# A recommendation tower on 8 cores: what paces POOL's first nine gathers

## The chip, the cores and the metric

One Trainium2 chip, all 8 cores, each with 256 of the 2048 rows of the batch and no traffic between them. The metric is the device time in microseconds of the slowest core. A core has TensorE (PE in the profile), VectorE (DVE), ScalarE (ACT), GpSimd (POOL) and SyncE (SP), which here only starts loads, and 16 DMA engines that all its queues share.

## The reference

```python
e = jnp.stack([tbl_0[ids[:, 0]], ..., tbl_39[ids[:, 39]]], axis=1)   # 2048 x 40 x 32
z = jnp.einsum('bke,kef,bkf->bk', e[:, I], W, e[:, J])               # the 780 pairs of fields, a 32x32 W for each
h = jnp.concatenate([z, dense_ctx], axis=1)                          # 2048 x 796
h = jnp.maximum(h @ W_top1 + b_top1, 0.0)                            # 512
h = jnp.maximum(h @ W_top2 + b_top2, 0.0)                            # 256
y = h @ W_top3
```

Twenty of the tables have 1000 or 1250 rows, the other twenty 12500 or 125000. Everything is float32.

## The kernel before, in words

The 40 fields are ten groups of four (`KIND = "HHHGHGGHGG"`). An embedding tile `emb[:, n, :]` holds group n as 4 x 32 partitions by 256 rows.

**Hot groups (H: 0, 1, 2, 4, 7)** hold the small tables and are looked up by matmul. A table is cut into chunks of 128 rows: 8 for each of the first three groups, 10 for the other two, 44 in all, numbered k. For each chunk `one_hots[:, k % 8]` is made from the broadcast ids `hot_idx`, either by VectorE in one `is_equal` (line 838) or by ScalarE in two activations, Abs and then Relu (lines 781 and 785). `look_up` (line 620) then multiplies the chunk of `table` with it, four matmuls at line 629 that show as eight in the trace, and adds one to the semaphore `hot_used`. Groups 0 to 2 go into the three slots of `t_ps`, groups 4 and 7 into `turn_bank`; ScalarE copies a finished group to `emb` (line 766).

**Cold groups (G: 3, 5, 6, 8, 9)** hold the large tables. POOL fetches them by indirect DMA (line 593), 8 gathers for a group (32 rows of the batch for each of its four fields), 40 in all; the text counts them as j from 0 to 39, so that gathers 0 to 7 are group 3 and gathers 8 to 15 group 5. When the eight of a group have landed, VectorE turns them into `emb` (line 863).

**Pairs.** The 780 pairs are 50 units. `fill_two` (line 656) multiplies embeddings with `w_sb` into two slots of `t_ps` (line 642), VectorE multiplies each unit with the other embeddings into a ring of six `prod` buffers (the product, line 855, which adds one to `p_ready`), and `drain_units` (line 684) sums over the dimension into `z_ps` (line 690). ScalarE copies `z_ps` to `z` (line 791), and the layers follow (lines 719, 734, 740).

**Order of the work.** All engines run in the order of one list, `ORDERED`, which a planner (class `Plan`, line 225) writes at build time. It keeps a clock of its own for TensorE, VectorE and ScalarE from assumed lengths (lines 184 to 190: `ONE_HOT` for a one-hot on VectorE, `ONE_HOT_ACT` on ScalarE, and so on, in units that are not the chip's) and assumed landings of loads and gathers. `next_one_hot` (line 256) gives each chunk to the engine that would have it ready first; `one_hots_before` (line 277) puts one-hots and turns into VectorE's order; `choose` (line 351) picks TensorE's next step. Each engine executes its share strictly in that order.

**POOL's order** (lines 583 to 600): it adds base rows to the ids, then for each j it may wait for `p_ready` (`GATHER_PACE`, line 469: how many products the planner sees finished by a time that grows by 4.2 per gather), issues the gather and clears the buffer `pause` (128 x 480, read by nobody), which spaces the gathers. In this kernel the pace is 0 up to gather 13, 2 at gather 14, 3, 5, 6 and 8 at gathers 15 to 18, and a wait is issued only where the number changes.

**Loads** (line 580) are issued by SyncE in one queue: ids, and for each hot group its broadcast ids and its table, with pieces of the weights between them, 12.55 MB in all.

Of the kernel before, what the change touches and what calls it, by code (L numbers as in the profile page):

```python
# [38 lines left out]
CHUNK_AT = [sum(CHUNKS[:g]) for g in range(HOT_GROUPS + 1)]  # L39
# [120 lines left out]
FIRST_GROUPS = T_RING  # L160
# [17 lines left out]

LATER_HALF = 0.9

PAUSE = 480
TRANSPOSE = 1.0

FILL, FILL_HALVES, DRAIN, MATMUL = 2.5, 4.6, 2.35, 1.0
# [2 lines left out]
FILL_DELAY = 0.6  # L187
LOOK_UP = 1.2
LENGTHS = {"look_up": LOOK_UP, "drain_units": DRAIN, "fill_two": 0.0, "layer1": 0.0}
ONE_HOT, ONE_HOT_ACT, PRODUCT, COPY, COPY2 = 1.95, 5.2, 2.75, 1.1, 1.6  # L190


def load_order():
# [31 lines left out]
class Plan:  # L225
# [30 lines left out]
    def next_one_hot(self):  # L256

        ready = LANDS["hot_ids", CHUNK_OF[len(self.one_hots)][0]]
        k = len(self.one_hots) - HOT_RING
        if k >= 0:  # L260
            if k >= len(self.looked_up):
                return None
            ready = max(ready, self.looked_up[k])
        return min((max(self.dve, ready) + ONE_HOT, "dve"), (max(self.act, ready) + ONE_HOT_ACT, "act"))

    def cold_at(self):

        return max(self.dve, self.gathered_at(self.cold)) + TRANSPOSE

# [7 lines left out]
    def one_hots_before(self, time, want=math.inf):  # L277


        while self.cold < COLD_GROUPS and (self.gathered_at(self.cold) <= self.dve or self.cold_at() <= time < math.inf):  # L280
            made = self.next_one_hot() if len(self.one_hots) < min(CHUNK_AT[-1], want) else None
            if made and made[0] + TRANSPOSE <= self.cold_at():
                break
# [182 lines left out]

GATHER_PACE = []
for _j in range(GATHERS * COLD_GROUPS):  # L470
    _before = PLAN.dve_done[:PLAN.done_before_turn[COLD_AT[_j // GATHERS]]]
    _time = START + GATHER_EVERY * _j - GATHER_BEHIND
    GATHER_PACE.append(len([time for time, what in _before if what == "product" and time <= _time]))


def tower(nc, ids, hot_ids, consts, hot_tables, dense_w, tables, weights, w1, w2, out):
    with ExitStack() as ctx:
        def sb(name, shape, dt=F32):
            return ctx.enter_context(nc.sbuf_tensor(name, shape, dt))
# [4 lines left out]
        def sem(name):  # L484
            return ctx.enter_context(nc.semaphore(name))
# [20 lines left out]
        blank2 = sb("blank2", [P, 1])  # L506
        pause = sb("pause", [P, PAUSE])

# [26 lines left out]
        hot_used = sem("hot_used")  # L535
# [4 lines left out]
        paused = sem("paused")  # L540
# [17 lines left out]
        @block.sync  # L558
        def _(sp):
            def load(what, i):  # L560
                own = slice(TABLE_AT[i], TABLE_AT[min(i + 1, HOT_GROUPS)]) if what == "table" else None
                if what == "first":
                    sp.dma_start(first[:, :], ids).then_inc(idx_loaded, 16)
                elif what == "hot_ids":
                    sp.dma_start(hot_idx[:, i, :], hot_ids[i:i + 1, :].broadcast_to([P, PER * ROWS])).then_inc(hot_loaded[i], 16)
                elif what == "table":
                    sp.dma_start(table[:, own], hot_tables[:, own]).then_inc(table_loaded[i], 16)
                elif what == "consts":
                    sp.dma_start(consts_sb[:, :], consts).then_inc(consts_loaded, 16)
                elif what == "weights":  # L570
                    first_col = PIECE_ENDS[i - 1] if i else 0
                    sp.dma_start(w_sb[:, first_col:PIECE_ENDS[i]], weights[:, first_col:PIECE_ENDS[i]]).then_inc(w_loaded[i], 16)
                elif what == "dense":
                    sp.dma_start(dense_sb[:, :], dense_w).then_inc(dense_loaded, 16)
                elif what == "w1":
                    sp.dma_start(w1_sb[:, :, :], w1).then_inc(w1_loaded, 16)
                else:
                    sp.dma_start(w2_sb[:, :, :], w2).then_inc(w2_loaded, 16)

            for what, i, _ in LOADS:  # L580
                load(what, i)

        @block.gpsimd
        def _(pool):
            pool.wait_ge(idx_loaded, 16)
            nc.gpsimd.tensor_tensor(rows[:, :], first[:, 0:BASES], first[:, BASES:NUMBERS], ALU.add).then_inc(rows_ready, 1)
            pool.wait_ge(rows_ready, 1)
            for i in range(COLD_GROUPS):
                for t in range(GATHERS):
                    j = GATHERS * i + t  # L590
                    if GATHER_PACE[j] and GATHER_PACE[j] != GATHER_PACE[j - 1]:
                        pool.wait_ge(p_ready, GATHER_PACE[j])
                    nc.gpsimd.indirect_dma_start(  # L593
                        gathered[:, i, t, :], None, tables[i],
                        bass.IndirectOffsetOnAxis(ap=rows[:, j:j + 1], axis=0),
                    ).then_inc(gather_done[i], 16)
                    done = nc.gpsimd.memset(pause[:, :], 0.0)  # L597
                    if j:
                        done._wait_ge(paused, j)
                    done.then_inc(paused, 1)  # L600

        @block.tensor
        def _(pe):
# [374 lines left out]
```

## Time and profile before

| | us |
|---|---|
| median of 3 runs (lowest, highest) | 120.48 (119.96, 120.58) |
| the profiled execution's own time | 120.63 |
| its span on the slowest core (core 2) | 119.1 |
| spans of the other cores | 117.3 to 118.3 |
| PE busy | 106.9 |
| DVE busy | 85.9 |
| POOL busy | 62.8 |
| ACT busy | 47.5 |
| 50 products, line 855 | 58.1 (mean 1.216) |
| 27 one-hots on DVE, line 838 | 25.3 (mean 1.001) |
| 40 gathers, line 593 | 41.4 (mean 1.034) |
| 40 clearings, line 597 | 21.0 (mean 0.525) |

The span runs from the first to the last instruction of a core; the time also has what lies around it. Times in the text are microseconds from the span's start on core 2, unless another core is named. A busy share is an average over stages, so the stages have to be read one at a time. Matmuls are pipelined, and their ends are modelled. The granted clock of TensorE is 1.00, its upper level of 2.4 GHz, on all cores.

### The profile page before, as it was taken

The numbers are of one execution on the slowest core, as the hardware profiler recorded it, in microseconds if no ns is written. First come the engines' busy times: TensorE is split into PE (matmuls) and PEld (weight loads), VectorE is DVE, ScalarE is ACT, GpSimd is POOL, SyncE is SP. The second block draws the span as 40 slices with busy tenths as digits, with TensorE's granted clock in tenths as the row PEclk, the third lists the DMA queues.
The fourth block names the chain that finished last, engine by engine and source line by source line (L and its number), as shares of the span: only waits on it lengthen the run. The fifth ranks groups of instructions, "written<-read, shape, count | busy, mean of one in ns | idle before, by whom it ended". The sixth has DMA issues, their size and how long they took to land.

```text
span 119.1 us, 2497 instructions; the slowest of 8 cores (117.3 to 119.1 us)
## 1 busy us (share of the span) xinstructions
PE 106.9 (90%) x1060; PEld 55.2 (46%) x1060; DVE 85.9 (72%) x85; ACT 47.5 (40%) x55; POOL 62.8 (53%) x85
## 2 busy tenths in 40 slices
PE   4938876768999878999999999999999999999993
PEld 3825221225463234554543554543344453588870
DVE  0079999977999579897798989888998987000200
ACT  4077533959999499993820000003000001200212
POOL 0698998988578985878888688730000000000000
DMA  1799999999999982100000000000000000000000
GB/s 47 195 326 338 355 268 233 308 320 395 284 286 325 285 297 98 21 11 6 11 11 11 8 9 17 11 6 0 6 0 0 0 0 6 0 0 0 0 0 0
DMA packets 3917, 13.37 MB, mean 112 GB/s; under 512 B 1073, under 2 KB 1842, under 8 KB 3522
## 3 DMA queue, kind: packets, MB, share of 16 engines
q1 hardware_dynamic: 2624, 12.55, 32.9%
q0 software_dynamic: 1280, 0.66, 3.7%
q8 instruction: 8, 0.13, 0.4%
q14 instruction: 3, 0.02, 0.1%
q10 hardware_dynamic: 2, 0.00, 0.0%
HBM read 13.21 MB, written 0.00 MB: 111 GB/s over the span
## 4 chain that ended last, share of the span: by engine, by line
PE 72%; DMA 14%; issue 5%; DVE 5%; ACT 1%; POOL 1%; SPq 1%; POOLq 0%
PE t_ps L642 23%; PE z_ps L690 16%; PE t_ps L629 11%; DMA gathered<-tbl,rows 8%; PE turn_bank L719 7%; PE t_ps L719 6%; DMA table<-hot_tables 6%; PE turn_bank L629 3%; DVE prod L855 3%; PE t_ps L734 3%; DVE one_hots L838 1%; PE t_ps L740 1%; PE z_ps L699 1%; POOL gathered L593 1%; POOL pause L597 0%
## 5 line engine op out<-in xcount | busy, mean ns | idle before, releaser
L855 DVE TENSOR_TENSOR prod<-t_ps,emb 128x1024 f32<-128x1024 f32 x50 | 58.1, 1216 | 6.4 <-PE t_ps L642 6.1
L593 POOL DMA_INDIRECT gathered<-tbl,rows x40 | 41.4, 1034 | 13.1 <-issue 6.7
L642 PE MATMUL t_ps<-emb,w_sb 32*128 32x256 f32 (+1 forms) x400 | 35.7, 400 | 2.5 <-ACT emb L766 1.6
L642 PEld LDWEIGHTS t_ps<-emb,w_sb 32*128 32x128 f32 (+1 forms) x400 | 23.4, 184 | 17.7 <-issue 11.4
L838 DVE TENSOR_SCALAR one_hots<-hot_idx,first 128x1024 f32<-128x1024 int32 x27 | 25.3, 1001 | 5.3 <-DMA hot_idx<-hot_ids 5.3
L690 PE MATMUL z_ps<-prod,consts_sb 128*32 128x512 f32 x192 | 24.8, 600 | 0.0
L597 POOL MEMSET pause<- 128x480 f32 x40 | 21.0, 525 | 0.0
L781 ACT ACTIVATE one_hots<-hot_idx,first 128x1024 f32<-128x1024 int32 x17 | 19.4, 1139 | 3.7 <-DMA hot_idx<-hot_ids 3.7
L785 ACT ACTIVATE one_hots<-one_hots,first 128x1024 f32<-128x1024 f32 x17 | 19.5, 1150 | 0.6
L791 ACT COPY z<-z_ps 128x512 f32<-128x512 f32 (+1 forms) x4 | 2.1, 532 | 42.4 <-PE z_ps L690 40.3
L629 PE MATMUL t_ps<-one_hots,table 128*32 128x256 f32 x192 | 13.3, 386 | 5.6 <-issue 3.6
L629 PE MATMUL turn_bank<-one_hots,table 128*32 128x256 f32 x160 | 12.1, 387 | 0.4 <-issue 0.3
L629 PEld LDWEIGHTS t_ps<-one_hots,table 128*32 128x32 f32 x192 | 5.0, 109 | 13.7 <-issue 8.4
L870 DVE TENSOR_SCALAR h<-t_ps,consts_sb 128x256 f32<-128x256 f32 x2 | 0.9, 480 | 11.9 <-PE t_ps L719 11.9
L719 PE MATMUL turn_bank<-z,w_sb 128*128 128x256 f32 x28 | 8.5, 409 | 0.0
L690 PEld LDWEIGHTS z_ps<-prod,consts_sb 128*32 128x32 f32 x192 | 4.7, 108 | 7.8 <-issue 4.9
L719 PEld LDWEIGHTS turn_bank<-z,w_sb 128*128 128x128 f32 x28 | 4.7, 189 | 6.6 <-issue 6.3
L629 PEld LDWEIGHTS turn_bank<-one_hots,table 128*32 128x32 f32 x160 | 3.9, 108 | 8.1 <-issue 6.4
L719 PE MATMUL t_ps<-z,w_sb 128*128 128x256 f32 x28 | 6.9, 386 | 0.0
L719 PEld LDWEIGHTS t_ps<-z,w_sb 128*128 128x128 f32 x28 | 5.2, 190 | 1.4 <-issue 0.7
L608 PE MATMUL z_ps<-blank 128*128 128x256 f32 x8 | 3.1, 528 | 1.6 <-DVE blank L874 1.6
L863 DVE STREAM_TRANSPOSE emb<-gathered 128x256 f32<-128x256 f32 x5 | 2.2, 437 | 2.7 <-DMA gathered<-tbl,rows 2.7
(28 smaller groups left out, 29.1 us busy)
## 6 DMA issues: line engine op xcount, KB each, us to landing
hot_idx<-hot_ids SPq DMA_DIRECT2D x5, 512.0 KB, 5.2
w_sb<-w SPq DMA_DIRECT2D x1, 1792.0 KB
w_sb<-weights SPq DMA_DIRECT2D x1, 1664.0 KB
table<-hot_tables SPq DMA_DIRECT2D x3, 512.0 KB, 6.9
w_sb<-weights SPq DMA_DIRECT2D x1, 1536.0 KB
table<-hot_tables SPq DMA_DIRECT2D x2, 640.0 KB
w_sb<-weights SPq DMA_DIRECT2D x1, 896.0 KB
gathered<-tbl,rows POOLq DMA_INDIRECT x40
```

Source lines behind the costliest of these rows:

```text
L593: nc.gpsimd.indirect_dma_start(gathered[:, i, t, :], None, tables[i], bass.IndirectOffsetOnAxis(ap=rows[:, j:j + 1], axis=0),).then_inc(ga ...
L597: done = nc.gpsimd.memset(pause[:, :], 0.0)
L608: nc.tensor.matmul(half, blank[:, 0:P], blank[:, :], start=True, stop=True)
L629: last = nc.tensor.matmul(into[DIM * q:DIM * (q + 1), :], table[:, col:col + DIM], one_hots[:, k % HOT_RING, q, :], start=(n < FIRST_GROUP ...
L642: return nc.tensor.matmul(t_ps[:, s % T_RING, j, :], w_sb[rows, col:col + P], emb[rows, f // PER, :], start=True, stop=True)
L690: last = nc.tensor.matmul(z_ps[DIM * c:DIM * (c + 1), :, :], sel[:, r, :], prod[:, (u + c // 2) % PROD_RING, 2 * (c % 2):2 * (c % 2) + 2, ...
L719: done = nc.tensor.matmul(h1_ps[m], *pair, start=((k, m) == FIRST_LATE), stop=((k, m) == LAST_OF_QUARTER[m]), skip_group_check=True)
L734: last = nc.tensor.matmul(t_ps[:, s2 % T_RING, 2 * m, :], w2_sb[:, k, P * m:P * (m + 1)], h1[:, k, :], start=(k == 0), stop=(k == M1 - 1))
L781: done = nc.scalar.activation(here, hot_idx[:, g, :], ACT.Abs, bias=row_number[:, c:c + 1], scale=-1.0)
L785: done = nc.scalar.activation(here, here, ACT.Relu, bias=one, scale=-1.0)
L838: done = nc.vector.tensor_scalar(one_hots[:, k % HOT_RING, :, :].rearrange("p q b -> p (q b)"), hot_idx[:, g, :], row_number[:, c:c + 1], ...
L855: done = nc.vector.tensor_tensor(result, first, second.broadcast_to([P, 2, 2, ROWS]), ALU.mult)
```

## The change

Gathers 1 to 8 wait, each, for a number of look-ups: `int(3.3 * j) - 2`, which is 1, 4, 7, 11, 14, 17, 21 and 24. The clearings behind gathers 0 to 7 go; from gather 8 on a clearing follows each gather as before. Two lengths of the planner change with it: a one-hot on VectorE counts 1.75 for the first 24 chunks and 2.2 for the other 20, in place of 1.95 for all. As the planner reads these, `ORDERED` and `GATHER_PACE` can change as well.

```diff
--- before.py
+++ after.py
@@ -178,7 +178,9 @@
 
 LATER_HALF = 0.9
 
+
 PAUSE = 480
+PACED_BY_LOOK_UPS, LOOK_UPS_EACH, LOOK_UPS_LESS = 9, 3.3, 2
 TRANSPOSE = 1.0
 
 FILL, FILL_HALVES, DRAIN, MATMUL = 2.5, 4.6, 2.35, 1.0
@@ -187,7 +189,7 @@
 FILL_DELAY = 0.6
 LOOK_UP = 1.2
 LENGTHS = {"look_up": LOOK_UP, "drain_units": DRAIN, "fill_two": 0.0, "layer1": 0.0}
-ONE_HOT, ONE_HOT_ACT, PRODUCT, COPY, COPY2 = 1.95, 5.2, 2.75, 1.1, 1.6
+ONE_HOT, ONE_HOT_LATER, ONE_HOT_ACT, PRODUCT, COPY, COPY2 = 1.75, 2.2, 5.2, 2.75, 1.1, 1.6
 
 
 def load_order():
@@ -261,7 +263,8 @@
             if k >= len(self.looked_up):
                 return None
             ready = max(ready, self.looked_up[k])
-        return min((max(self.dve, ready) + ONE_HOT, "dve"), (max(self.act, ready) + ONE_HOT_ACT, "act"))
+        length = ONE_HOT if len(self.one_hots) < CHUNK_AT[FIRST_GROUPS] else ONE_HOT_LATER
+        return min((max(self.dve, ready) + length, "dve"), (max(self.act, ready) + ONE_HOT_ACT, "act"))
 
     def cold_at(self):
 
@@ -466,6 +469,7 @@
 
 
 
+assert int(LOOK_UPS_EACH * (PACED_BY_LOOK_UPS - 1)) - LOOK_UPS_LESS <= CHUNK_AT[FIRST_GROUPS]
 GATHER_PACE = []
 for _j in range(GATHERS * COLD_GROUPS):
     _before = PLAN.dve_done[:PLAN.done_before_turn[COLD_AT[_j // GATHERS]]]
@@ -588,16 +592,19 @@
             for i in range(COLD_GROUPS):
                 for t in range(GATHERS):
                     j = GATHERS * i + t
+                    if 0 < j < PACED_BY_LOOK_UPS:
+                        pool.wait_ge(hot_used, int(LOOK_UPS_EACH * j) - LOOK_UPS_LESS)
                     if GATHER_PACE[j] and GATHER_PACE[j] != GATHER_PACE[j - 1]:
                         pool.wait_ge(p_ready, GATHER_PACE[j])
                     nc.gpsimd.indirect_dma_start(
                         gathered[:, i, t, :], None, tables[i],
                         bass.IndirectOffsetOnAxis(ap=rows[:, j:j + 1], axis=0),
                     ).then_inc(gather_done[i], 16)
-                    done = nc.gpsimd.memset(pause[:, :], 0.0)
-                    if j:
-                        done._wait_ge(paused, j)
-                    done.then_inc(paused, 1)
+                    if j >= PACED_BY_LOOK_UPS - 1:
+                        done = nc.gpsimd.memset(pause[:, :], 0.0)
+                        if j >= PACED_BY_LOOK_UPS:
+                            done._wait_ge(paused, j + 1 - PACED_BY_LOOK_UPS)
+                        done.then_inc(paused, 1)
 
         @block.tensor
         def _(pe):
```

## Rows read from the trace of the kernel before

**Rows 1.** Page, part 4: the chain that ended last, by engine.

```profile
PE 72%; DMA 14%; issue 5%; DVE 5%; ACT 1%; POOL 1%; SPq 1%; POOLq 0%
```

**Rows 2.** Timeline, VectorE: start us, us, line, operation, out<-in, count.

```profile
6.75 18.68 DVE L838 TENSOR_SCALAR one_hots<-hot_idx,first 128x1024 f32<-128x1024 int32 x20 [5.29 <-DMA hot_idx<-hot_ids]
...
9.65 0.73 DVE L838 TENSOR_SCALAR one_hots<-hot_idx,first 128x1024 f32<-128x1024 int32 x1
...
10.31 1.30 DVE L838 TENSOR_SCALAR one_hots<-hot_idx,first 128x1024 f32<-128x1024 int32 x1
...
11.53 1.96 DVE L838 TENSOR_SCALAR one_hots<-hot_idx,first 128x1024 f32<-128x1024 int32 x2
```

**Rows 3.** Timeline, POOL (in brackets: idle before, and its releaser).

```profile
9.35 1.20 POOL L593 DMA_INDIRECT gathered<-tbl,rows  x1 [0.17 <-issue]
...
10.55 0.51 POOL L597 MEMSET pause<- 128x480 f32 x1
...
16.86 1.20 POOL L593 DMA_INDIRECT gathered<-tbl,rows  x1 [0.17 <-issue]
...
18.74 1.20 POOL L593 DMA_INDIRECT gathered<-tbl,rows  x1 [0.17 <-issue]
...
36.54 0.95 POOL L593 DMA_INDIRECT gathered<-tbl,rows  x1 [0.16 <-issue]
...
37.49 0.51 POOL L597 MEMSET pause<- 128x480 f32 x1
...
38.30 1.07 POOL L593 DMA_INDIRECT gathered<-tbl,rows  x1 [0.30 <-issue]
```

**Rows 4.** Timeline, TensorE: look-ups of the first three groups.

```profile
8.96 2.37 PE L629 MATMUL t_ps<-one_hots,table 128*32 128x256 f32 x40 [1.89 <-DMA table<-hot_tables]
...
24.82 1.07 PE L629 MATMUL t_ps<-one_hots,table 128*32 128x256 f32 x16 [0.38 <-issue]
```

**Rows 5.** Chain in order of time, 29 to 46: start us, us, what.

```profile
30.27 0.72 issue
...
32.61 9.86 DMA gathered<-tbl,rows
...
42.95 1.65 DVE one_hots L838 x2
```

**Rows 6.** Timeline, VectorE, 26 to 43.

```profile
26.07 0.45 DVE L863 STREAM_TRANSPOSE emb<-gathered 128x256 f32<-128x256 f32 x1 [0.65 <-DMA gathered<-tbl,rows]
...
30.40 2.36 DVE L855 TENSOR_TENSOR prod<-t_ps,emb 128x1024 f32<-128x1024 f32 x2 [0.18 <-PE t_ps L642]
...
37.45 2.99 DVE L838 TENSOR_SCALAR one_hots<-hot_idx,first 128x1024 f32<-128x1024 int32 x3
...
42.50 0.45 DVE L863 STREAM_TRANSPOSE emb<-gathered 128x256 f32<-128x256 f32 x1 [2.07 <-DMA gathered<-tbl,rows]
```

**Rows 7.** Windows: busy us (instructions) by engine, granted clock, DMA share, GB/s.

```profile
30.00:42.50 12.50, 11.62 (x145) 5.35 (x141) 10.09 (x10) 10.56 (x12) 9.72 (x13) 1.00 1.01 293
...
42.50:46.00 3.50, 2.67 (x36) 1.04 (x32) 3.50 (x5) 3.44 (x4) 2.60 (x4) 1.00 0.68 244
...
46.00:60.00 14.00, 14.00 (x176) 6.93 (x172) 11.94 (x12) 10.69 (x11) 11.42 (x15) 1.00 0.08 16
```

**Rows 8.** Cores: spans; POOL and VectorE timelines of cores 3 and 6.

```profile
core 2: 119.1 us, clock 1.000
...
core 6: 117.3 us, clock 1.000
...
32.85 0.95 POOL L593 DMA_INDIRECT gathered<-tbl,rows  x1 [0.16 <-issue]
...
41.09 0.45 DVE L863 STREAM_TRANSPOSE emb<-gathered 128x256 f32<-128x256 f32 x1 [0.42 <-DMA gathered<-tbl,rows]
...
32.69 0.95 POOL L593 DMA_INDIRECT gathered<-tbl,rows  x1 [0.17 <-issue]
...
40.43 0.43 DVE L863 STREAM_TRANSPOSE emb<-gathered 128x256 f32<-128x256 f32 x1
```


## The prediction

> **What bounds the kernel now.** I started with the chain of waits on the page [rows 1]: TensorE carries 72% of it, but 14% is DMA, and most of that is one piece of 9.86 us, a gather [rows 5]. The timeline of VectorE [rows 2] shows what the change aims at. Two one-hots made side by side take different times: the one at 9.65 hands over to the next at 10.31, 0.66 us later; the one that begins at 10.31 holds until the next at 11.53, 1.22 (the look-up stage repeats this pattern, 20 one-hots in 18.68 us, 0.93 each). POOL's timeline [rows 3] says why: its clearing of `pause` ran from 10.55 to 11.06, inside the long one. So a clearing of 0.51 costs VectorE 1.22 - 0.66 = 0.56. VectorE paces the look-ups: TensorE does five of them (40 matmuls, eight a look-up) in 2.37 and then idles [rows 4].
>
> The chain drawn in order of time [rows 5] shows what comes after. Gather 15 (counting from 0; the last of the second cold group, line 593) is issued at 32.61, because gather 14 had waited for the second product. It lands 9.86 later, and VectorE, idle 2.07 us, turns group 5 at 42.50 [rows 6]. VectorE works in order, so product 8 stands behind this turn. From there to the end TensorE and VectorE work without a gap of note; TensorE is busy in every microsecond of 46 to 60 [rows 7]. So **the end follows the turn of group 5**. The cores agree [rows 8]: on core 6 the turn comes at 40.43, with no wait, and its span is 117.3; on core 2 it comes at 42.50 and the span is 119.1.
>
> **The change, part by part.** *Removed: eight clearings (gathers 0 to 7).* The first was over before VectorE began, so seven fall in the look-up stage. Of the first 24 chunks VectorE makes 19 today (and one more for the next group, hence the 20); with the new `ONE_HOT` I followed the planner's rules and get 20, the other 4 on ScalarE. Twenty at 0.66 from 6.75 end at about 20.0; ScalarE's pair per chunk does not end later. Look-up 23 then ends near 21.0, two look-ups of 0.43 (2.37 / 5 less the pipeline's start) behind the last one-hot, against 25.89 today [rows 4]. That is **4.9 us won** in this stage.
>
> *Added: a wait ahead of gathers 1 to 8.* They want 1, 4, 7, 11, 14, 17, 21 and 24 look-ups. Behind each wait POOL's whole queue stands, and nothing else uses that queue but gathers. Gather 8 wants all 24, so it can't leave before 21.0 plus what a start costs after a wait. That cost is in [rows 5]: the product releases POOL, then 0.72 of issue from 30.27, and gather 14 starts at 30.99. So 21.8 at the earliest; **today it starts at 18.74** [rows 3]. The faster look-ups don't make up for the condition.
>
> The gap between two gathers without a clearing is nowhere in the trace. Today it is 0.68 (0.51 of clearing and 0.17), and 0.81 where a wait that is long met stands in it (36.54 + 0.95 = 37.49, clearing to 38.00, gather at 38.30 with 0.30 of issue) [rows 3]. An engine whose queue had run ahead of the gather would have hidden this 0.13, so I read 0.81 as the time that POOL needs from the end of one gather to the next, clearing or not; it also fits the 0.72 behind a wait that is not met. The bounds are 0.17 and 0.81; I take **0.81**, the row that is nearest to the new form (a wait between two gathers). A gather itself took 1.20 beside one-hots and 0.95 beside products [rows 3].
>
> The sum at 0.81: look-up 0 ends at 9.4 to 9.6, gather 1 starts at 10.35. Gathers 2 to 6 follow at 1.20 + 0.81 = 2.01: 20.4 for gather 6. The one-hots are over, so 0.95 + 0.81 twice: gather 7 at 22.2, gather 8 at 23.9. From there clearings return: seven steps of 1.63 and two waits of 0.13 (planner's pace, by hand: gather 13 gets a wait for two products, the others keep theirs) give gather 15 at 35.6, **3.0 later** than 32.61. At 0.17 the look-ups decide instead: 21.8 + 11.4 + 0.26 = 33.5, 0.9 later. In both, the 1.4 us that gather 14 waits for a product today is used up.
>
> *Landing.* Loads keep the DMA engines busy (share 1.01) to 42.5, and 0.68 of the time behind it [rows 7]. Gather 15 needs 9.86 on core 2 and, from 32.85 to 41.09, 8.24 on core 3 [rows 8]. At 35.6 it meets the end of the loads, so the old 9.86 is the upper end and 8.24 the lower: it lands between 43.8 and 45.5, **middle 44.6, 2.1 us later** than 42.50.
>
> *Gather 7 and group 3.* It starts at 22.2 in place of 16.86 and its group lands at perhaps 29 to 31 (26.07 today [rows 6]). Product 2 began at 30.40 today and would begin between that and 33 (the turn, then 1.5 to 2 of TensorE's fill). VectorE's last one-hots ahead of the turn end at 40.44 today [rows 6]; even 2.6 later they stay hidden behind gather 15. The 4.9 us won ahead of it run into this same wait: products 0 and 1 come early, and then VectorE stands for group 3.
>
> *Planner.* By hand again: the first pair of products comes ahead of the turn of group 3, chunk (3,1) goes to ScalarE, the drain of unit 6 behind the last look-up of group 4. Still two one-hots lie between the turn of group 5 and product 8 (1.65 [rows 5]). All of this lies ahead of the turn, under gather 15: nothing. If that cover went, the moved drain would cost its own 1.0 at most. Behind the turn one chunk (4,2) moves from VectorE to ScalarE and the same units follow: between -0.3 and +0.3, taken as nothing.
>
> The sum against the profiled execution (120.63, span 119.1): +2.1 gives 122.7. The median of the runs shown is 120.48, 0.15 below it, so 122.6.
>
> *The port.* The trace has a gather beside one-hots at 1.20, 0.25 above the undisturbed one, and ending 0.24 behind a boundary between two one-hots (10.55 against 10.31) [rows 2, 3]. The Trainium skill, "SBUF — State Buffer", on the doors into SBUF, says that VectorE in a two-port mode and GpSimd lock each other out of a shared pair for a whole instruction, and that a gather's descriptors can't be written meanwhile. The trace agrees for the clearing; by the page a gather could wait longer than 0.25 once no clearing parts the one-hots, and that is the last rival below, which is priced from rows.
>
> **The rivals.** *Short gaps* (0.17 to 0.3): gather 15 starts at 33.5 and lands between 41.7 and 43.4, middle 42.6: about 120.6, between 119.7 and 121.4. For it: no row shows a gap without a clearing. Against it: the 0.13 that a met wait adds.
>
> *Faster: the landing does not follow the issue.* Fewer gathers in the queues while the tables load could let the weights in sooner, and gather 15 could find emptier engines. The point from which this decides is a flight under about 7 us at a start of 33.5 (under 5 at 35.6). Then the turn comes when VectorE is ready, as on core 6 today, and the span goes to about 117.5: 119.0 us. For it: core 6 turned group 5 without waiting, 7.74 behind the issue [rows 8], and three other cores did the like. Against it: the share stays at 1.01 to 42.5, and the bytes are the same.
>
> *No effect*: group 5 lands at 42.5 whatever the issue, because the slowest engine has a backlog; 120.5. I count it with the short gaps.
>
> *The one-hots starve the gathers.* Were gather 1 held until the last one-hot at 20.0, the others would follow 0.95 + 0.81 apart: gather 8 at 32.3, gather 15 at 44.0, the turn near 53, about 131 us. Against it: the gathers of today pass two boundaries of one-hots and take them at once.
>
> **How the numbers follow.** Long gaps 0.56 (122.6, from 121.3 to 123.9: landing 1.3 to 3.0 later and 0.3 on each side). Short gaps or no effect 0.27. Faster 0.14. Starved 0.03. About 0.5% (0.6 us) is what a measurement can tell here from no change: 119.9 to 121.1. Faster takes 0.14 and 0.02 of the short gaps; slower takes 0.56, 0.03 and 0.03 of the short gaps; 0.22 is left for no difference. From 119.5 to 123.8 all but about 0.18 is held: some two thirds of the faster case, the upper edge of the long gaps and starvation lie outside. The likeliest case alone has 121.3 to 123.9.
>
> **What would show it.** Right: one-hots 0.66 apart from 6.75 to 20; the last look-up of `t_ps` near 21; gather 8 at 22 to 24 and gather 15 at 33 to 36, with issue or a look-up ahead of gathers 1 to 8 and no product ahead of 14; VectorE idle 3 us or more ahead of the second turn, on every core; from that turn to the end the same 76.6 us as today. Wrong: a gap below 0.3 between two waiting gathers; gather 15 starting before 33; a flight below 7 us; a turn of group 5 that follows a one-hot at once; or a stretch behind the turn that is a microsecond shorter, which would mean that ScalarE's early chunks were worth something after all.

## The result and the profile after

The kernel after takes 123.34 us (median of 4 runs, 122.85 at the lowest) against 120.53 for the kernel before on the same chip: a ratio of 1.022, 95% interval 1.017 to 1.028. The change makes it slower by about 2.7 us. Here and below a median is of all executions (one of these four took 134.2), a ratio leaves the disturbed ones out, and three profiles fell in disturbed ones (lower counts, no waits, clearings from gather 15) and are read only roughly. The profiled execution took 123.58 with a span of 122.0, on core 3. Core 4 is the quickest; the clock is no longer 1.000 on any core.

The cores of the kernel after:

```profile
core 3: 122.0 us, clock 0.958
core 4: 118.3 us, clock 0.986
```

The page of the kernel after; its line numbers are 7 above those of before (one-hot 845, gather 599, clearing 604, turn 870):

```profile
PE 72%; DMA 13%; ACT 9%; issue 3%; SPq 1%; DVE 0%; POOL 0%
...
L599 POOL DMA_INDIRECT gathered<-tbl,rows x40 | 40.2, 1005 | 19.2 <-PE t_ps L636 11.5
...
L845 DVE TENSOR_SCALAR one_hots<-hot_idx,first 128x1024 f32<-128x1024 int32 x26 | 18.7, 779 | 8.7 <-DMA hot_idx<-hot_ids 8.6
...
L604 POOL MEMSET pause<- 128x480 f32 x32 | 16.9, 529 | 0.0
```

The removal did what it was to do. One-hots on VectorE cost 18.7 us in place of 25.3, and a mean of 0.78 in place of 1.00. POOL now idles 11.5 us for look-ups. So 6.6 us of VectorE's work are gone and the kernel is slower: the question is which wait took their place.

Timeline of VectorE on core 3, kernel after (start, length, what, idle before and its releaser):

```profile
7.24 4.07 DVE L845 TENSOR_SCALAR one_hots<-hot_idx,first 128x1024 f32<-128x1024 int32 x6 [5.79 <-DMA hot_idx<-hot_ids]
12.06 9.69 DVE L845 TENSOR_SCALAR one_hots<-hot_idx,first 128x1024 f32<-128x1024 int32 x14 [0.75 <-DMA hot_idx<-hot_ids]
...
27.11 2.36 DVE L862 TENSOR_TENSOR prod<-t_ps,emb 128x1024 f32<-128x1024 f32 x2 [2.53 <-issue]
30.92 0.45 DVE L870 STREAM_TRANSPOSE emb<-gathered 128x256 f32<-128x256 f32 x1 [1.45 <-DMA gathered<-tbl,rows]
33.84 2.36 DVE L862 TENSOR_TENSOR prod<-t_ps,emb 128x1024 f32<-128x1024 f32 x2 [2.48 <-PE t_ps L649]
...
42.01 1.41 DVE L845 TENSOR_SCALAR one_hots<-hot_idx,first 128x1024 f32<-128x1024 int32 x2
44.85 0.45 DVE L870 STREAM_TRANSPOSE emb<-gathered 128x256 f32<-128x256 f32 x1 [1.43 <-DMA gathered<-tbl,rows]
```

Fourteen one-hots in 9.69 are 0.69 each, where twenty in 18.68 were 0.93 [rows 2]. But the turn of group 3 comes at 30.92 (26.07 before), product 2 at 33.84 (30.40), and the turn of group 5 at 44.85 (42.50 on the slowest core before) [rows 6]. It still waits for the landing of gather 15, 1.43 us here. Over the eight cores that turn moved from 40.4 to 42.5 (mean 41.2) to 41.6 to 44.9 (mean 43.3); the stretch from it to the end went from 76.3 to 77.3 to 76.4 to 77.2, unchanged. So what the change costs lies ahead of the turn of group 5.

POOL on core 3, kernel after: gathers 6, 7, 8 and 15.

```profile
21.82 0.94 POOL L599 DMA_INDIRECT gathered<-tbl,rows  x1 [1.48 <-PE t_ps L636]
23.03 0.94 POOL L599 DMA_INDIRECT gathered<-tbl,rows  x1 [0.27 <-issue]
25.95 0.94 POOL L599 DMA_INDIRECT gathered<-tbl,rows  x1 [1.98 <-PE t_ps L636]
...
37.34 0.95 POOL L599 DMA_INDIRECT gathered<-tbl,rows  x1 [0.16 <-issue]
```

Gather 8 leaves at 25.95, where it left at 18.74 [rows 3], and it waited 1.98 for look-up 23. The gap ahead of gather 7, where a wait but no clearing stands between two gathers, is 0.27. From gather 8 the clearings pace the rest: 11.39 us to gather 15.

TensorE on core 3, kernel after: the look-ups of the first three groups, the first fill, and the second, behind the turn of group 3.

```profile
9.77 7.50 PE L636 MATMUL t_ps<-one_hots,table 128*32 128x256 f32 x104 [2.11 <-DMA table<-hot_tables]
...
23.64 1.50 PE L636 MATMUL t_ps<-one_hots,table 128*32 128x256 f32 x24 [1.83 <-ACT one_hots L792]
25.94 1.15 PE L649 MATMUL t_ps<-emb,w_sb 32*128 32x256 f32 x16 [0.80 <-ACT emb L773]
...
31.73 2.09 PE L649 MATMUL t_ps<-emb,w_sb 32*128 32x256 f32 x16 [3.22 <-DVE emb L870]
```

The same sixteen matmuls take 1.15 at 25.94 and 2.09 at 31.73, behind 3.22 us of idle time. Three windows of core 3 say why (the third number from the right is the granted clock, then DMA share and GB/s):

```profile
9.00:15.00 6.00, 5.23 (x68) 3.27 (x72) 5.25 (x9) 2.75 (x3) 2.09 (x2) 0.72 1.00 312
...
30.00:35.00 5.00, 3.27 (x26) 1.75 (x28) 1.60 (x3) 4.94 (x6) 4.50 (x7) 0.53 1.00 248
35.00:40.00 5.00, 5.00 (x46) 3.16 (x48) 3.82 (x5) 4.90 (x6) 4.50 (x8) 0.79 1.03 296
```

From 30 to 35 the granted clock is 0.53, nearly all of it the lower level of 1.2 GHz; before, it was 1.00 throughout.

The chain of waits of the kernel after, in order of time (core 3), where it leaves the first look-ups:

```profile
21.87 1.16 issue
23.03 7.87 DMA gathered<-tbl,rows
30.92 0.46 DVE emb L870
31.37 0.35 issue
31.73 2.09 PE t_ps L649 x16
```

The chain now goes through gather 7 and group 3, and then through TensorE, without a gap until 58.50; behind that it passes through ScalarE's one-hots (ACT has 9% of the chain on the page, and had 1% before [rows 1]). Before, it went through gather 15 [rows 5]. That is a second theory, and the experiments had to part the two.

### The profile page after: what moved, and what is told of

Its sections match the earlier page's. It is cut to its first block, busy times and chain, and to the rows that moved or that the text cites. A ratio compares the mean times of both kernels' runs of the same rounds, so it can differ in the third digit from the quotient of the medians.

```text
span 122.0 us, 2499 instructions; the slowest of 8 cores (118.3 to 122.0 us)
## 1 busy us (share of the span) xinstructions
PE 108.5 (89%) x1060; PEld 59.7 (49%) x1060; DVE 79.3 (65%) x84; ACT 49.7 (41%) x57; POOL 57.5 (47%) x77
## 3 DMA queue, kind: packets, MB, share of 16 engines
q1 hardware_dynamic: 2624, 12.55, 33.9%
## 4 chain that ended last, share of the span: by engine, by line
PE 72%; DMA 13%; ACT 9%; issue 3%; SPq 1%; DVE 0%; POOL 0%
PE t_ps L649 25%; PE z_ps L697 17%; PE t_ps L636 7%; PE turn_bank L636 7%; DMA gathered<-tbl,rows 6%; DMA table<-hot_tables 6%; PE t_ps L726 6%; PE turn_bank L726 6%; ACT one_hots L792 4%; ACT one_hots L788 4%; PE t_ps L741 3%; PE t_ps L747 1%; PE z_ps L706 1%; ACT z L798 0%; ACT z_ps L802 0%
## 5 line engine op out<-in xcount | busy, mean ns | idle before, releaser
L862 DVE TENSOR_TENSOR prod<-t_ps,emb 128x1024 f32<-128x1024 f32 x50 | 57.9, 1216 | 12.7 <-PE t_ps L649 7.2
L599 POOL DMA_INDIRECT gathered<-tbl,rows x40 | 40.2, 1005 | 19.2 <-PE t_ps L636 11.5
L649 PE MATMUL t_ps<-emb,w_sb 32*128 32x256 f32 (+1 forms) x400 | 37.3, 421 | 4.6 <-DVE emb L870 3.2
L649 PEld LDWEIGHTS t_ps<-emb,w_sb 32*128 32x128 f32 (+1 forms) x400 | 24.8, 195 | 22.1 <-issue 14.6
L845 DVE TENSOR_SCALAR one_hots<-hot_idx,first 128x1024 f32<-128x1024 int32 x26 | 18.7, 779 | 8.7 <-DMA hot_idx<-hot_ids 8.6
L788 ACT ACTIVATE one_hots<-hot_idx,first 128x1024 f32<-128x1024 int32 x18 | 20.5, 1138 | 4.2 <-DMA hot_idx<-hot_ids 4.2
L792 ACT ACTIVATE one_hots<-one_hots,first 128x1024 f32<-128x1024 f32 x18 | 20.7, 1149 | 0.6
L604 POOL MEMSET pause<- 128x480 f32 x32 | 16.9, 529 | 0.0
L636 PEld LDWEIGHTS t_ps<-one_hots,table 128*32 128x32 f32 x192 | 7.2, 121 | 10.2 <-ACT one_hots L792 3.4
L615 PE MATMUL z_ps<-blank 128*128 128x256 f32 x8 | 3.7, 609 | 1.6 <-DVE blank L881 1.6
L773 ACT COPY emb<-t_ps 128x256 f32<-128x256 f32 x3 | 1.1, 373 | 8.2 <-PE t_ps L636 8.2
## 6 DMA issues: line engine op xcount, KB each, us to landing
table<-hot_tables SPq DMA_DIRECT2D x2, 640.0 KB, 18.9
```

Of the source, the lines that this page charges most:

```text
L599: nc.gpsimd.indirect_dma_start(gathered[:, i, t, :], None, tables[i], bass.IndirectOffsetOnAxis(ap=rows[:, j:j + 1], axis=0),).then_inc(ga ...
L615: nc.tensor.matmul(half, blank[:, 0:P], blank[:, :], start=True, stop=True)
L636: last = nc.tensor.matmul(into[DIM * q:DIM * (q + 1), :], table[:, col:col + DIM], one_hots[:, k % HOT_RING, q, :], start=(n < FIRST_GROUP ...
L649: return nc.tensor.matmul(t_ps[:, s % T_RING, j, :], w_sb[rows, col:col + P], emb[rows, f // PER, :], start=True, stop=True)
L788: done = nc.scalar.activation(here, hot_idx[:, g, :], ACT.Abs, bias=row_number[:, c:c + 1], scale=-1.0)
L792: done = nc.scalar.activation(here, here, ACT.Relu, bias=one, scale=-1.0)
```

## The experiments

Two theories. **T1**, the forecast's: the end follows the landing of gather 15, which is late because gather 8 waits for all 24 look-ups. **T2**, from the chain above: group 3 is late, TensorE idles for it and comes back at the lower clock, and all behind moves. Beside them stands the planner's new order as a suspect of its own. In the table, times are of the profiled execution, mean over the eight cores; the ratio is to the kernel before on the same chip, with its 95% interval. Where no interval stands, the times scattered too much for one.

| run | gather 8 | turn of group 3 | gather 15 | turn of group 5 | median us | ratio |
|---|---|---|---|---|---|---|
| before | 18.9 | 26.2 | 32.9 | 41.2 | 120.53 | 1 |
| after | 23.5 | 29.7 | 35.2 | 43.3 | 123.34 | 1.022 (1.017, 1.028) |
| after, again | 23.4 | 29.4 | 35.0 | 43.3 | 123.31 | 1.018 (1.008, 1.028) |
| waits, old order | 24.7 | 29.7 | 36.6 | 45.0 | 125.79 | 1.040 (1.033, 1.048) |
| new order alone | 18.9 | 30.9 | 35.2 | 43.2 | 123.32 | 1.015 (1.005, 1.025) |
| all clearings back | 26.4 | 31.4 | 37.8 | 45.4 | 126.45 | none |
| lower counts | 21.5 | 29.1 | 34.1 | 42.7 | 123.98 | 1.015 (1.009, 1.021) |
| blanks in the gap | 23.1 | 29.4 | 35.3 | 44.1 | 124.93 | none |
| no waits, no clearings | 15.0 | 31.1 | 35.3 | 43.5 | 127.71 | 1.058 (1.051, 1.064) |
| clearings from gather 15 | 23.6 | 29.4 | 34.9 | 43.1 | 125.52 | none |
| counts moved by one | 21.6 | 28.4 | 33.6 | 42.5 | 122.67 | 1.013 (1.008, 1.019) |
| counts moved by two | 19.4 | 27.2 | 31.7 | 40.5 | 120.92 | 1.002 (0.998, 1.006) |
| the same, gather 8 waits for 24 | 23.2 | 27.3 | 34.8 | 43.2 | 124.57 | 1.033 (1.027, 1.039) |
| counts moved by three | 18.0 | 26.9 | 31.8 | 40.4 | 120.38 | 0.992 (0.988, 0.996) |

The time goes with the turn of group 5, though less with its mean in the table than with the turn of the latest core, since the slowest core makes the time. The latest turn is at 41.7 (counts moved by three) to 49.8 (no waits), and 42.5 both before and with the counts moved by two; the time of a profiled execution lies 78.1 to 80.4 above its latest turn in all fourteen profiles. Gather 8 waiting for 24 costs something more behind the turn, which is taken up below.

### The waits with the old order

```diff
-ONE_HOT, ONE_HOT_LATER, ... = 1.75, 2.2, ...
+ONE_HOT, ONE_HOT_LATER, ... = 1.95, 1.95, ...
```

> The waits and the missing clearings of the change, with both planner lengths put back to 1.95, so that the order of the work is that of before. Theory (the end follows the landing of gather 15, and the waits delay its issue): gather 8 starts at 21 to 25 on each core as in the changed kernel, gather 15 at 34 to 37, the turn of group 5 at 42 to 45, and the time is 1.5 to 3.5 us above before (ratio 1.013 to 1.029). Rival (the new order of the work costs the time): within 0.5% of before.

1.040, above the range of the theory (1.029 at most) and far from its rival. The waits without the new order cost twice what the whole change costs. With the old order the turn of group 3 stands ahead of products 0 and 1, so VectorE waits for a late group 3 with products ready behind it, and product 2 begins at 33.5 to 36.0 (30.9 to 33.8 in the kernel after). VectorE on core 1:

```profile
43.83 2.98 DVE L845 TENSOR_SCALAR one_hots<-hot_idx,first 128x1024 f32<-128x1024 int32 x3
46.73 0.43 DVE L870 STREAM_TRANSPOSE emb<-gathered 128x256 f32<-128x256 f32 x1
```

The turn of group 5 at 46.73 follows a one-hot without idle time, and so it does on all eight cores. In this kernel it is VectorE's own work, made late by group 3, and not the landing of gather 15 that the turn waits for. The end still follows the turn (76.9 to 77.5 from it), but the theory's second half does not hold here.

### The new order alone

```diff
-ONE_HOT, ONE_HOT_ACT, ... = 1.95, ...
+ONE_HOT, ONE_HOT_LATER, ONE_HOT_ACT, ... = 1.75, 2.2, ...
```

This is the kernel before, all clearings and no look-up waits, with the planner's two lengths.

> Only the planner's two lengths of the change (1.75 and 2.2), with no waits on look-ups and all 40 clearings. Theory: gather 15 starts near 32.6 to 33.5 as before, the turn of group 5 comes at 40.4 to 42.6, and the time is within 0.6 us of before (ratio 0.995 to 1.005). Rival (the new order costs the time): 1.5 to 3 us above before, with a gap behind the turn of group 5 where TensorE waits for ScalarE's one-hots.

1.015 (1.005 to 1.025). The theory, no effect within 0.5%, missed; the rival had the size, but not the place. VectorE on core 0, then gather 13 on POOL:

```profile
28.01 2.36 DVE L856 TENSOR_TENSOR prod<-t_ps,emb 128x1024 f32<-128x1024 f32 x2 [2.00 <-issue]
30.29 0.43 DVE L864 STREAM_TRANSPOSE emb<-gathered 128x256 f32<-128x256 f32 x1
32.25 4.62 DVE L856 TENSOR_TENSOR prod<-t_ps,emb 128x1024 f32<-128x1024 f32 x4 [1.53 <-issue]
```

```profile
31.14 0.95 POOL L594 DMA_INDIRECT gathered<-tbl,rows  x1 [2.83 <-DVE prod L856]
```

Group 3 had landed long before: the turn at 30.29 waits for nothing but its place behind two products, which wait for look-ups that the clearings make late. POOL's pace then holds gather 13 for these two products (the last row, 2.83 idle), and gather 15 leaves at 34.4 to 36.6. So this loss too reaches the end through gather 15. The order and the waits don't add up, 1.5% and 4.0% against 1.8 to 2.2% together: the new order suits a group 3 that comes late.

### Filling TensorE's gap

```diff
+                if u == 2:
+                    slot_free(s[0])
+                    for _ in range(10):
+                        nc.tensor.matmul(t_ps[:, s[0] % T_RING, 0, :], blank[:, 0:P], blank[:, :], start=True, stop=True)
                 unit_ready(u)
```

Ten matmuls of a blank ahead of the second fill keep TensorE busy while it waits for group 3; the fill then overwrites what they wrote.

> The changed kernel with ten blank matmuls of 128x256 ahead of the second fill, in a slot of t_ps that this fill overwrites, so that TensorE doesn't stand idle before the turn of group 3. They leave every result as it is. Theory: TensorE's lower clock in 30 to 36 us is hidden under the wait for gather 15; its granted clock there rises to 1.0, product 7 ends about 1.5 to 2 us earlier, VectorE waits longer ahead of the turn of group 5, and the time stays within 0.5 us of the changed kernel. Rival (the clock is what costs): 1 to 2 us below the changed kernel.

124.93 beside 123.31 for the kernel after on that chip, with too much scatter for a ratio. The granted clock did rise, to 1.000 on five cores. On every core but 1 the blanks themselves stood in the way of the fill (the fill began 1.2 to 4.3 us behind the turn, against 0.8 to 1.0 in the kernel after). On the six cores other than 2 and 7, product 7 came 0.9 to 2.8 us earlier than in the execution of the kernel after on that chip, and the turn of group 5 moved by -1.3 to +1.1, in the mean +0.2. That speaks for T1, from six cores of one execution. The time was to stay within 0.5 us of the kernel after and is 1.6 above it, and cores 2 and 7, where the blanks held the fill back by 3.9 and 4.3 us, are among the three slowest.

### The kernel after once more

> The changed kernel once more, on the chip of the other three, as their measure: 1.5 to 3.5 us above before (ratio 1.013 to 1.029).

1.018 (1.008 to 1.028), as expected: the first result repeats.

### No waits, and no clearings either

```diff
-                    if 0 < j < PACED_BY_LOOK_UPS:
-                        pool.wait_ge(hot_used, int(LOOK_UPS_EACH * j) - LOOK_UPS_LESS)
```

> The changed kernel without the waits on look-ups: no clearings behind gathers 0 to 7, nothing in their place, the new order of the work. Theory (the waits delay gather 8 and with it gather 15): gather 8 starts near 15, gather 15 near 30 (now held by products), the turn of group 5 at 37 to 40, and the time is 1 to 4 us below before (ratio 0.967 to 0.992). Rival (early gathers crowd the loads, which is what the pacing is for): the hot ids and tables land 1 us or more later, the last look-up of the first three groups is no earlier than in the changed kernel, and the time is at or above before.

1.058 (1.051 to 1.064), the slowest of all, where the theory expected 1 to 4 us below the kernel before. POOL and TensorE on core 1, the slowest core:

```profile
5.53 0.94 POOL L597 DMA_INDIRECT gathered<-tbl,rows  x1 [0.27 <-issue]
...
13.52 1.13 POOL L597 DMA_INDIRECT gathered<-tbl,rows  x1 [0.27 <-issue]
```

```profile
14.50 0.62 PE L634 MATMUL t_ps<-one_hots,table 128*32 128x256 f32 x4 [1.04 <-issue]
15.98 1.13 PE L634 MATMUL t_ps<-one_hots,table 128*32 128x256 f32 x4 [0.86 <-issue]
17.50 1.26 PE L634 MATMUL t_ps<-one_hots,table 128*32 128x256 f32 x4 [0.40 <-issue]
```

Gather 7 leaves at 13.52. But from 12.7 to 22 TensorE does four matmuls in 1.5 us, with idle time that the profile puts down to nothing it sees. Look-up 23 ends at 32.1 there, at 30.3 on core 3, and between 23.5 and 27.3 on the others. The stretch is one of a single die, cores 0 to 3: from 12.7 to 19 the cores 0 to 3 do 35, 14, 42 and 18 matmuls of look-ups and the cores 4 to 7 do 72 to 96, where the kernel before does 60 to 68 on every core. POOL's pace then holds gather 13 behind products 0 and 1, 13.64 us on core 1 and 4.46 to 11.20 on the others, so that gather 15 leaves at 31.9 to 40.5 although gather 8 left at 14.5 to 15.5. By the ratio, then, some pacing of the gathers is worth having. What stalls TensorE in that stretch was not found, and the rival that early gathers crowd the loads has no support on core 1: there the loads' packets landed at most 1 us later than in the kernel before. It is not the loading of code either: no packet of the instruction queue falls between the start and 24 us on cores 1 and 3.

### Lower counts for the same gathers

```diff
-PACED_BY_LOOK_UPS, LOOK_UPS_EACH, LOOK_UPS_LESS = 9, 3.3, 2
+PACED_BY_LOOK_UPS, LOOK_UPS_EACH, LOOK_UPS_LESS = 9, 2.4, 1
```

> The changed kernel with looser counts, int(2.4 * j) - 1: gathers 1 to 8 want 1, 3, 6, 8, 11, 13, 15 and 18 look-ups. Theory: gather 8 starts at 18 to 20, about 2.5 us earlier than in the changed kernel, gather 15 at 31 to 33, and the time falls by 1.5 to 3 us against the changed kernel, to between 1 us below and 1 us above before. Rival (the order of the work costs it, or the missing clearings): no more than 0.5 us below the changed kernel.

1.015 (1.009 to 1.021), where a fall to within 1 us of the kernel before was expected. Gather 8 comes 2 us earlier, gather 15 only 1.1: on cores 4 to 7 it starts 2.0 us behind product 2, which now holds it, the next wait in line.

### Clearings from gather 15 only

```diff
-                    if j >= PACED_BY_LOOK_UPS - 1:
+                    if j >= 15:
 ...
```

> The changed kernel with clearings only from gather 15 on, so that gathers 8 to 14 follow each other without one; the waits stay. A gap between gathers was 0.27 there without a clearing and 0.68 with one. Theory: gather 15 starts 2 to 3 us earlier, but the turn of group 5 can come only 0.9 to 2.1 us earlier, since VectorE gets ready for it that late (group 3 is as late as before): 0.7 to 2 us below the changed kernel. Rival (the landing doesn't follow the issue): within 0.4 us of the changed kernel.

125.52 (lowest 124.60), no interval, 2.2 us above the kernel after in the medians, where 0.7 to 2 us below it were expected. Gather 14 left at 29.6 to 32.0 in place of 31.8 to 35.7, and gather 15 all the same at 32.9 to 36.7, 2.0 us behind product 2, which its count asks for. On cores 0 to 2 the turn of group 5 then follows a one-hot without idle time. A faster chain of gathers buys nothing while the products hold its last one.

### All clearings back beside the waits

```diff
-                    if j >= PACED_BY_LOOK_UPS - 1:
+                    if j >= 0:
 ...
```

> The changed kernel with all 40 clearings put back beside the waits. Theory: the one-hots lose some 0.56 us for each clearing that falls among them, the last look-up comes 2 to 4 us later, each gather waits for it in turn, and the time is 1.5 to 4 us above the changed kernel. Rival (it is the missing clearings that cost): at or below the changed kernel.

126.45 (lowest 125.02), no interval, within what the theory expected. Gather 8 is 2.9 us later than in the kernel after, and the turn of group 5 2.1 us later. Its lowest time is 1.7 us above the median of the kernel after (123.34) and 2.5 above the lowest (122.48), on another chip whose kernel before takes 120.85. Beside the waits, then, dropping the clearings helps, as far as a comparison without an interval can tell; the waits cost more than it gives.

### The counts moved by one, two and three gathers

```diff
-                    if 0 < j < PACED_BY_LOOK_UPS:
-                        pool.wait_ge(hot_used, int(LOOK_UPS_EACH * j) - LOOK_UPS_LESS)
+                    if n < j < PACED_BY_LOOK_UPS:
+                        pool.wait_ge(hot_used, int(LOOK_UPS_EACH * (j - n)) - LOOK_UPS_LESS)
```

With n = 1, 2 and 3 gather 8 waits for 21, 17 and 14 look-ups in place of 24, and the first n gathers behind gather 0 wait for none.

> The changed kernel with the counts moved by one gather: gather 1 doesn't wait, gathers 2 to 8 want 1, 4, 7, 11, 14, 17 and 21 look-ups. Both theories below (through group 3, and through group 5) expect gather 7 near 19 and gather 8 near 20.5 in place of 21 to 25, and 1 to 2.5 us below the changed kernel, near 121. If early gathers only crowd the loads, the last look-up comes later by 1 us or more and nothing is won.

> The changed kernel with the counts moved by two gathers: gathers 1 and 2 don't wait, gathers 3 to 8 want 1, 4, 7, 11, 14 and 17 look-ups. Both theories: gather 7 starts at 16 to 18 as before the change, group 3 lands at 25 to 27, TensorE's gap ahead of the second fill shrinks to under 2 us and its granted clock in 30 to 35 is 1.0; gather 15 starts at 30 to 32.5, product 8 at 41 to 43.5, and the time is 2.5 to 5 us below the changed kernel, that is at or below before (ratio 0.98 to 1.0).

> The counts moved by three gathers: gathers 1 to 3 wait for nothing, gathers 4 to 8 for 1, 4, 7, 11 and 14 look-ups. Theory (the end follows the landing of gather 15, which follows the start of gather 8): gather 8 starts between 17.5 and 19.5, gather 15 between 30 and 32 (one that product 2 holds no earlier than the product), the turn of group 5 is 0 to 1 us earlier than with the counts moved by two, and the time is 119.8 to 120.9, 0.2 to 0.8% below the kernel before at best. Rival 1 (products hold gather 15, or VectorE is not ready for the turn before it lands): no difference to the counts moved by two, 120.5 to 121.2. Rival 2 (gathers bunched at the start take something from the look-ups, as with no waits at all): the last of the first 24 look-ups later than 25 on some cores, and the time above 122.

1.013, 1.002 and 0.992. Gather 8 leaves at 21.6, 19.4 and 18.0, and the turn of group 5 comes at 42.5, 40.5 and 40.4. With n = 1 the gain is less than expected (122.67, where it was to be near 121), with n = 2 it is 0.1 us less than the 2.5 at least, with n = 3 it is in the range. **Moving the counts by two undoes the whole loss.** Whether moving them by three makes the kernel faster than before is not settled: the ratio says by 0.8% (0.4 to 1.2%), but the medians of all executions, 120.38 and 120.76, are only 0.3% apart, and in the four slowest of the twelve, 121.25 to 122.03, it is a single core that is late, as core 5 is in the profile below. POOL and VectorE on core 4 with n = 3: gathers 4 and 8, then the turns of groups 3 and 5.

```profile
10.01 0.95 POOL L599 DMA_INDIRECT gathered<-tbl,rows  x1 [0.48 <-PE t_ps L636]
...
17.74 1.32 POOL L599 DMA_INDIRECT gathered<-tbl,rows  x1 [1.33 <-PE t_ps L636]
```

```profile
25.71 0.43 DVE L870 STREAM_TRANSPOSE emb<-gathered 128x256 f32<-128x256 f32 x1
...
39.38 0.45 DVE L870 STREAM_TRANSPOSE emb<-gathered 128x256 f32<-128x256 f32 x1 [3.07 <-DMA gathered<-tbl,rows]
```

On core 4 VectorE waits 3.07 for group 5, so the landing of gather 15 is still what the turn waits for. From n = 2 to n = 3 gather 8 gains another 1.4 us and gather 15 nothing (31.7 and 31.8), because product 2 holds it on cores 1, 3, 5, 6 and 7, where it leaves 2.0 behind that product. The gain ends there. On core 5, the slowest of n = 3, that product is late for another reason. TensorE:

```profile
28.07 1.94 PE L636 MATMUL turn_bank<-one_hots,table 128*32 128x256 f32 x16 [3.10 <-DMA table<-hot_tables]
29.94 2.09 PE L649 MATMUL t_ps<-emb,w_sb 32*128 32x256 f32 x16
```

Here it waits 3.10 us for a table, the fill behind takes 2.09, product 2 is at 32.1 and gather 15 at 34.1.

### Group 3 early, group 5 late

```diff
-                    if 0 < j < PACED_BY_LOOK_UPS:
-                        pool.wait_ge(hot_used, int(LOOK_UPS_EACH * j) - LOOK_UPS_LESS)
+                    if 2 < j < PACED_BY_LOOK_UPS:
+                        pool.wait_ge(hot_used, 24 if j == 8 else int(LOOK_UPS_EACH * (j - 2)) - LOOK_UPS_LESS)
```

The counts moved by two, but gather 8 alone waits for all 24 again. This parts T1 from T2.

> As shift2, but gather 8 still wants all 24 look-ups: group 3 (gathers 0 to 7) early, group 5 (gathers 8 to 15) as late as in the changed kernel. Theory of the forecast (the end follows the landing of gather 15): gather 15 starts at 33 to 36 and the time is within 0.6 us of the changed kernel. Rival, which the chain of waits of the changed kernel puts first (gather 7 lands late, TensorE has idled, works at half clock and is late itself): the time falls by 1.5 us or more, to near that of shift2. If both chains end within some tenths of each other, it falls by 0.5 to 1.5 us.

1.033, beside 1.002 for the counts moved by two on the same chip. The turn of group 3 is as early as there (27.3 and 27.2), product 7 too (36.0 in both), and the turn of group 5 is as late as in the kernel after (43.2 and 43.3). Gathers 8 and 15 on POOL of core 2, then VectorE:

```profile
24.50 0.94 POOL L599 DMA_INDIRECT gathered<-tbl,rows  x1 [5.50 <-PE t_ps L636]
...
35.89 0.95 POOL L599 DMA_INDIRECT gathered<-tbl,rows  x1 [0.17 <-issue]
```

```profile
27.96 0.44 DVE L870 STREAM_TRANSPOSE emb<-gathered 128x256 f32<-128x256 f32 x1
...
37.15 1.41 DVE L845 TENSOR_SCALAR one_hots<-hot_idx,first 128x1024 f32<-128x1024 int32 x2
45.01 0.45 DVE L870 STREAM_TRANSPOSE emb<-gathered 128x256 f32<-128x256 f32 x1 [6.45 <-DMA gathered<-tbl,rows]
```

An early group 3 only turns into 6.45 us of waiting, and a late gather 8 alone, beside the counts moved by two, costs 3.1%. **T1 holds** for the kernel after, in this sense: with group 3 early the loss stays. The reverse, gather 15 early beside a late group 3, no run has, since its count makes gather 15 wait for product 2, which is late with group 3; so how much a late group 3 would cost by itself stays open. The run is even slower than the kernel after, 1.2 us in the medians and outside the 0.6 that T1 expected, with the same turn of group 5. TensorE on core 2, then its windows:

```profile
46.35 1.61 PE L636 MATMUL turn_bank<-one_hots,table 128*32 128x256 f32 x16 [3.56 <-DVE one_hots L845]
47.89 2.33 PE L649 MATMUL t_ps<-emb,w_sb 32*128 32x256 f32 x16
```

```profile
42.50:46.00 3.50, 0.28 (x8) 0.00 (x0) 0.99 (x2) 3.44 (x4) 3.02 (x5) 1.00 0.86 294
46.00:60.00 14.00, 13.64 (x150) 6.68 (x154) 11.64 (x12) 5.49 (x7) 10.10 (x13) 0.88 0.15 48
```

TensorE ran out of work at 42.8, and the fill at 47.89 takes 2.33 where one takes 1.15. The clock from 46 to 60 is 0.88. The stretch from the turn to the end is 76.2 to 78.9 here, 76.3 to 77.2 in the kernel after, where all eight cores have a clock of 1.00 from 46 to 60. It goes with the clock from core to core: 76.2 and 76.3 on cores 1 and 6, which have 1.00 in that window, 76.8 to 78.9 on the other six, which have 0.80 to 0.93. T2's mechanism (an idle TensorE comes back at the lower clock) is thus seen. It costs where the end hangs on TensorE, behind the turn of group 5, which is where this run loses more than the kernel after. How much of that is the idle time and how much the clock was not parted.

## Why the prediction came out as it did

The forecast said 122.6 (119.5 to 123.8); it is 123.34. It had the direction, the size and the place right: the turn of group 5 was to be 2.1 us later, and is so in the mean over the cores (2.35 on the slowest). How far the size was luck shows by its steps:

- **The end follows the turn of group 5**: right. No run has an early end with a late turn of group 5, and the run with group 3 early shows that gather 15 sets that turn in the kernel after.
- **Seven clearings removed, one-hots 0.66 apart**: right (0.69). **Look-up 23 at 21.0**: missed. It ends between 21.2 and 25.1, in the mean 22.6. The twenty one-hots of VectorE end at 20.8 on core 4, 21.75 on core 3; the second broadcast of ids comes late (0.75 of idle time in front of the 14), and core 3 waits 1.83 more for ScalarE's last one-hot, behind a stretch with TensorE at a clock of 0.72. I took "ScalarE does not end later" for granted.
- **A gap of 0.81 without a clearing**: wrong, and it was the forecast's main choice. Behind a wait that is long met it is 0.27 to 0.31 (cores 1 and 2 ahead of gather 8). Seven of the eight cores start gather 8 within 1.5 us of gather 7, which had itself waited for its 21 look-ups; on the six cores other than 1 and 2 it starts 0.80 or 0.81 behind the end of look-up 23, so there that look-up sets it. What happened is the short-gap rival's path, where the look-ups decide, with look-ups later than it assumed. The 0.13 behind a met wait was one row, read for a rule.
- **Gather 8 at 23.9, gather 15 at 35.6**: 22.0 to 26.0 and 33.9 to 37.3, means 23.5 and 35.2. These are near by luck, since two errors cancel: gaps too long by 0.5 for each gather, against look-ups 1.6 us too early in the mean.
- **The flight of gather 15, 8.24 to 9.86**: from its start to the turn it is 7.5 to 8.9 in the kernel after, mean 8.1: the lower bound was the better term. On core 3 two more errors cancel: gather 15 starts at 37.34, 1.7 later than the sum had it, and flies 7.51, 1.5 less than the middle of the two bounds.
- **Group 3 stays hidden behind gather 15**: right for the sign, but the cover was thin. I expected 3 us or more of idle time ahead of the turn of group 5 on every core; it is 0.89 to 2.10, and 1.43 on core 3. Product 7 moved from 36.6 to 39.1 in the mean. Had gather 15 landed at 42.5 on core 3, the turn would still have waited for the one-hots that end at 43.42 (42.01 + 1.41), 0.9 later than before. So of the 2.35 us the landing decides all, but 0.9 stands second in line. The term that failed is the 1.5 to 2 us from the turn of group 3 to product 2: it took 2.92 (30.92 to 33.84), as TensorE had idled 3.22 and its fill took 2.09.
- **The new order ahead of the turn, nothing**: wrong by itself. The order alone moves the turn by 2.0 us in the mean and costs 1.5%, since gather 13 then waits for products 0 and 1, which stand behind look-ups that the clearings make late. Beside the waits it costs nothing to be seen, as gathers 9 to 15 follow gather 8 at the clearings' pace on five of the eight cores and within 0.6 us of it on the others, and it spares some: with the old order the change would cost 4.0%.
- **Behind the turn, nothing (-0.3 to +0.3)**: held over the cores, 76.8 and 76.7 in the mean; the slowest core has 77.1 against 76.6. The planner's order was right by hand up to chunk (4,1). Later it gives more chunks of group 7 to ScalarE than I had foreseen, and the last look-up of that group ends at 65.1 in the mean over the cores, in place of 59.3. TensorE loses about 1 us for it between 60 and 80 on core 3 (19.04 busy of 20.00, where it was 20.00 before), and the chain that ended last goes through these one-hots. Over the cores the stretch from the turn to the end does not show it.
- **The one-hots starve the gathers** (0.03): no. A gather beside one-hots takes 0.94 to 1.44 on core 3.

In the time of the slowest core, the sum was 2.1; the turn gave 2.35 and what lies behind it 0.5.

The Trainium skill, "SBUF — State Buffer", section "SBUF: two separate sides", says that the port pair which GpSimd shares with VectorE in a two-port mode goes to whichever starts first, for its whole instruction, and that the other is blocked. The trace agrees as to the price of the clearings (one-hots at 0.69 without them, 1.22 for one beside a clearing [rows 2, 3]); that a gather starves under one-hots that follow each other closely, no row here shows.

## What to carry to other kernels

A count that paces a queue is a due time in disguise: before it is chosen, read at what count each item leaves today. Gather 8 left at 18.74 [rows 3], and by then the kernel before had done 15 look-ups on that core, and core 3 of the kernel after some 15 too (104 matmuls, 13 look-ups, by 17.27, and 8 more by 21.81). A wait for 24 moved it by 4.6 us in the mean; a wait for 17 costs nothing and one for 14 is the best version, if not a clear gain. And an item behind the waiting one inherits the wait: gathers 9 to 15, which had no count of their own to pace them, were the ones that mattered. When work ahead of a wait gets shorter, look for what stands second in line (here the products' count and group 3), since that is where the gain stops.

## What the runs showed of the hardware

- Two gathers with a met wait but no clearing between them start as little as 1.21 us apart (gap 0.27, kernel after, core 1); with a clearing of 0.51 they start 1.63 apart. Behind a wait that was not met, gather 8 starts 0.80 or 0.81 us after the modelled end of look-up 23 (kernel after, six cores).
- TensorE comes back from idle stretches of 3.2 and 3.6 us (kernel after, core 3; group 3 early, core 2) at the lower level: 2.09 and 2.33 us for a fill that takes 1.15 at 2.4 GHz, with a granted clock of 0.53 in the 5 us around the first. The Trainium skill, "TensorE: Matmul & The Clock Gate", section "What's actually happening", describes this as a gate: the throttled level is the default and activity releases it. The rows agree, and so does the run with blank matmuls, in which the granted clock went to 1.000 on five cores and the time did not fall.
- Without waits and clearings, cores 1 and 3 have a stretch of 6 to 9 us behind 12.7 in which TensorE does four matmuls in 1.5 us, less than a third of its pace before it (44 and 42 in the 3 us from 9 to 12). Cores 0 and 2, of the same die, are slowed less (35 and 42 matmuls from 12.7 to 19), cores 4 to 7 not (72 to 96). In none of the other profiles here does a core do fewer than 48 in that window; what links the stretch to nine gathers 1.2 to 1.7 us apart stays open.
